# Four GNN layers on eight cores: row b_t issued second, key rows copied part by part, leaky step by head, and the last graph's output in two banks

## The chip, the cores and the metric

One Trainium2 chip, all 8 NeuronCores (cores 0 to 3 are one die, 4 to 7 the other). The batch of 32 graphs is split by fours; the cores don't talk to each other. The time is the device time of the slowest core in microseconds (us), the median of three runs.

## The reference

Each graph has 256 nodes with 128 features and a weighted 256 x 256 adjacency with 2 nonzero entries per row in the mean. All is float32. Each layer sees h = relu(layernorm(x)) and adds its result to x.

```python
# layer 0: two hops mixed by a gate; b_t is the bias of the gate
f_hom = (adj @ ((h @ theta) * norm)) * norm
gate = sigmoid(h @ W_t + b_t);  x = x + elu(gate * f_hom + (1 - gate) * (h @ W_h))
# layer 1: normalised Laplacian on layernorm(h), softplus; layer 2: adj @ h, 128 -> 512 -> 128, rmsnorm, silu
# layer 3: graph attention, 8 heads; then the output
feat = (h @ fc_w + fc_b).reshape(heads);  q = feat @ q_w + q_b;  k = feat @ k_w + k_b
masked = leaky_relu(q + k.T + (1 - adj) * -1e9, 0.01)
out = softmax(masked) @ feat
x = x + sigmoid(out.reshape(n, heads * dim) @ fp_w + fp_b + h)
```

## The kernel before, in words

Each core works on four graphs, p = 0 to 3. A graph's 256 rows are two halves r (or i, m) of 128 partitions. There is no scheduler: every engine has its instructions written out by hand in one fixed order, in which the graphs and layers are interleaved, and semaphores tie the engines together. An instruction that waits holds back everything behind it on its engine.

*Start.* SyncE (SP) issues the loads of x and A of all four graphs, then the small weights. ScalarE (ACT) issues theta (L505), loads its table of Ln and Exp (L521), issues W_h (L508), W_t (L511) and W_self (L518), computes the first layernorm's deviation (`log_var(0,0)`, L546; `rstd(0,0)`, L550), and only then issues b_t (`load_b_t`, L513, the DMA at L515) into row 0 of the zeroed tile `bt_pad`. `project(p, r)` (L1653) multiplies the transposed rows `ht` by the three weights side by side and adds ones x `bt_pad`; its first call waits for all four loads (`i_proj`, L1655) and for `relu_ht0(0)` (L552, L554), which writes `ht`. `hop0(0)` (L1671) is the first product with the adjacency; its matmuls are written by `mm` (L1575), with the names ps_s<-y,AT. TensorE (PE) fills free places with `keep_warm`, a product of the identity with itself into `ps_o`.

*Keys.* Layer 3's logits are one matmul with 128 partitions of contraction: `qk_cols` holds the queries and keys of all heads in three bfloat16 parts (high at partitions 0 to 15, mid at 32 to 47, low at 64 to 79), and `key_rows` the keys as rows. `logits_high` (ACT, L635) writes the high part (C_QK), then VectorE (DVE) computes the rest (`logits_rest`, L1254), the mid part (`logits_mid`, L1259) and the low part (`logits_low`, L1263, `qk_split` = 3). `keys(p)` on SP (L304) waits for `qk_split` = 3 and then issues three copies SBUF to SBUF of 4 KB, one per part, all by the helper at L265. `scores(p, 0, 0)` (L1768) waits for all of them.

*Attention.* A unit is two heads of one graph; there are 16 (four per graph), in a ring of four tiles S. `scores` (PE) -> `row_minimum` (DVE, L1280: adds the mask, writes S, keeps the minimum) -> `leaky` (DVE, L1285: the small `nm` at L1290, then one instruction over all 1024 columns of S at L1293, `leaky_ready`) -> four `exp` (ACT, L678, one per head and row half k, of which only the one with k = 0 waits for `leaky_ready`) -> `reciprocal` (DVE) -> `normalise` (POOL, L428; the last two units on DVE) -> `turn_weights` (PE, L1794) -> `et_evac` (ACT or DVE) -> `attend(p, u, j)` (PE, L1798, matmuls at L1810), which adds both heads' products for both row halves i into the one bank `ps_o`.

*End.* After the last `attend`, for each graph: `final_in` (DVE, L1320, L1324) adds the bank to ZH, `final_sigmoid` (ACT, L692, L694), `final_out` (DVE, L1326, L1328) adds the residual, `store` (SP, L315) writes 128 KB to HBM. `final_in(3)` waits for all of graph 3's products. `ps_x[3]`, the bank that graph 3 used in the layers before, is free by then.

Of the kernel before, what the change touches and what calls it, by code (L numbers as in the profile page):

```python
# [14 lines left out]
def four_layer_gnn_kernel(nc, x, adj, theta, w_h, w_t, b_t, gamma, beta, w_self, w_neigh, epsilon,  # L15
# [40 lines left out]
    with ctx:  # L56
# [128 lines left out]
        feature_banks = [[ps_t, ps_o]] + [banks[::-1] for banks in layer_banks[1:]]  # L185
        turn_banks = [[ps_t, ps_t]] + [[ps_t, ps_x[0]]] * 3
        prep_bank = ps_t


        i_proj = sem("i_proj")  # L190
# [72 lines left out]
        def _(sp):  # L263
# [40 lines left out]
            def keys(p):  # L304

                sp.wait_ge(p_rows, p % 2 + 1)
                sp.wait_ge(qk_split[p], 3)
                if p >= 2:

                    sp.wait_ge(scored, 2 * UNITS * (p - 1))  # L310
                for part in range(3):
                    load(key_rows[p % 2][ROWS + part:ROWS + part + 1, :, :],
                         qk_cols[p][GROUP * part + HEADS:GROUP * part + 2 * HEADS, :], keys_ready[p])

            def store(p):  # L315
                sp.wait_ge(result_ready, p + 1)
                load(out_v[p], x_in[p][:, :, :], stored)

            for i in range(2):
                mark_rows(i)  # L320
            for p in range(GRAPHS):
                keys(p)
            for p in range(GRAPHS):
                store(p)
            sp.wait_ge(stored, LOADED * GRAPHS)

        @block.gpsimd
        def _(pool):
            def prep_const():
                pool.memset(bt_pad[:, :], 0.0)  # L330
                pool.memset(ident[:, :], 0.0).then_inc(p_const, 1)
                pool.memset(ones[:, :], 1.0)
                pool.memset(ones_bf[:, :], 1.0).then_inc(p_pick, 1)
                pool.wait_ge(p_const, 1)
                pool.affine_select(out=ident[:, :], in_=ident[:, :], compare_op=ALU.not_equal, fill=1.0,  # L335
                                   base=0, pattern=[[-1, P]], channel_multiplier=1).then_inc(p_const, 1)

# [165 lines left out]
        def _(act):  # L503
            def load_theta():
                act.dma_start(w_proj[:, 0:D], theta).then_inc(i_proj, LOADED)  # L505
# [166 lines left out]
            def exp(p, u, k):  # L672

                n = UNITS * p + u
                if k == 0:
                    act.wait_ge(leaky_ready, n + 1)
                scores_ = S[n % RING][:, k // 2, k % 2, :]
                ins = act.activation(scores_, scores_, ACT.Exp, bias=nm[n % RING][:, k:k + 1], scale=-1.0,  # L678
                                     accum_out=sm[n % RING][:, k:k + 1])
                if k == 3:  # L680
                    ins.then_inc(exp_ready, 1)
# [10 lines left out]
            def final_sigmoid(p):  # L692
                act.wait_ge(z_final, p + 1)
                act.activation(ZH[p][:, :, :], ZH[p][:, :, :], ACT.Sigmoid).then_inc(sigmoid_ready, 1)  # L694

            load_theta()
            table_log_exp()
            load_w_h()
            load_w_t()
            load_w_self()  # L700
            log_var(0, 0)
            rstd(0, 0)
            load_b_t()
            adj_evac(0)
            relu_ht0(0)
            degree_logs(0)
# [252 lines left out]
            et_evac(3, 3, 0)  # L959
            final_sigmoid(1)  # L960
            final_sigmoid(2)
            final_sigmoid(3)

        @block.vector
        def _(dve):
# [319 lines left out]
            def leaky(p, u):  # L1285

                n = UNITS * p + u
                b = n % RING
                dve.wait_ge(minimum_ready, 2 * n + 2)
                dve.scalar_tensor_tensor(out=nm[b][:, :], in0=mx[b][:, :], scalar=SLOPE, in1=mx[b][:, :],  # L1290
                                         op0=ALU.mult, op1=ALU.min)
                flat = S[b][:, :, :, :].rearrange("p j i n -> p (j i n)")
                dve.scalar_tensor_tensor(out=flat, in0=flat, scalar=SLOPE, in1=flat, op0=ALU.mult, op1=ALU.min)\  # L1293
                    .then_inc(leaky_ready, 1)

            def reciprocal(p, u):
                n = UNITS * p + u
# [22 lines left out]
            def final_in(p):  # L1320
                dve.wait_ge(bias_added[p], 2)
                dve.wait_ge(attended, 2 * UNITS * (p + 1))
                flat = ZH[p][:, :, :].rearrange("p r d -> p (r d)")
                dve.tensor_tensor(flat, ps_o[:, 0:R * D], flat, ALU.add).then_inc(z_final, 1)  # L1324

            def final_out(p):  # L1326
                dve.wait_ge(sigmoid_ready, p + 1)
# [238 lines left out]
            et_evac(3, 3, 1)  # L1566
            final_out(1)
            final_out(2)
            final_in(3)
            final_out(3)  # L1570

        @block.tensor
        def _(pe):
# [224 lines left out]
            def attend(p, u, j):  # L1798

                n = 2 * (UNITS * p + u) + j  # L1800
                h = 2 * u + j
                pe.wait_ge(et_ready[j], UNITS * p + u + 1)
                if u == 0 and j == 0:
                    pe.wait_ge(g_taken[p], 2 * R)
                    if p > 0:

                        pe.wait_ge(z_final, p)
                for i in range(HALVES):
                    for m in range(HALVES):
                        last = pe.matmul(ps_o[:, i * D:(i + 1) * D], ET[j][:, m, i * P:(i + 1) * P], G[p][:, m, h, :],  # L1810
                                         start=(h == 0 and i == 0 and m == 0),
                                         stop=(h == HEADS - 1 and m == HALVES - 1), skip_group_check=True)
                last.then_inc(attended, 1)


            pe.wait_ge(p_const, 2)
            keep_warm(1)
            keep_warm(1)
            keep_warm(1)
# [250 lines left out]
```

## Time and profile before

| | |
|---|---|
| median of 3 runs | 141.55 us (141.18 to 142.17) |
| the profiled execution's own time | 141.37 us |
| its span, first to last instruction of the slowest core (core 3) | 139.5 us |
| spans of the eight cores | 135.3 to 139.5 us |
| busy share of core 3's span | PE 91%, DVE 82%, ACT 81%, POOL 58% |

The profile tells of one execution, in us from the first instruction; matmuls are pipelined, so a busy TensorE isn't one at its peak. 1.87 us of the 141.37 lie outside the span.

### The profile page before, as it was taken

How to read it: one execution, taken by the hardware profiler on the slowest of the kernel's cores; microseconds unless marked ns; L12 is line 12 of the kernel's file. 1: busy time of each engine (PE TensorE's matmuls, PEld its weight loads, DVE VectorE, ACT ScalarE, POOL GpSimd, SP SyncE). 2: the span in 40 equal slices, each digit the busy share in tenths (PEclk: the TensorE clock that was granted, in tenths of full speed). 3: DMA queues.
4: the chain of work that ended last, by engine and by line, in shares of the span. 5: the costliest groups of instructions: out<-in, count | busy, mean ns of one | idle time of the engine just before them, and what ended most of it. 6: DMA issues, size and time to landing. Idle time of an engine off the chain costs nothing.

```text
span 139.5 us, 3056 instructions; the slowest of 8 cores (135.3 to 139.5 us)
## 1 busy us (share of the span) xinstructions
PE 127.4 (91%) x895; PEld 112.6 (81%) x895; DVE 114.2 (82%) x496; ACT 112.8 (81%) x342; POOL 81.6 (58%) x125
## 2 busy tenths in 40 slices
PE   4759999999899999699899799998999999999990
PEld 4747778888799979588688798896889998999980
DVE  0472499999998799889999988998889988849842
ACT  3153799977779997698998989999998998998931
POOL 8920455065558227970294479799998988982000
PEclk9999999999999999999999999999999999999999
DMA  3898760000000000000000000000000000000013
GB/s 76 236 261 107 264 171 5 2 6 0 0 5 0 2 0 0 6 5 2 0 2 0 8 0 0 0 0 8 0 0 4 5 5 0 0 0 5 0 48 102
DMA packets 6765, 4.66 MB, mean 33 GB/s; under 512 B 697, under 2 KB 6366, under 8 KB 6750
## 3 DMA queue, kind: packets, MB, share of 16 engines
q1 hardware_dynamic: 6172, 4.22, 11.7%
q10 hardware_dynamic: 578, 0.26, 0.8%
q8 instruction: 7, 0.11, 0.3%
q14 instruction: 8, 0.07, 0.2%
HBM read 3.88 MB, written 0.52 MB: 32 GB/s over the span
## 4 chain that ended last, share of the span: by engine, by line
PE 54%; DVE 22%; DMA 10%; ACT 5%; issue 4%; SPq 3%; DVEq 0%
PE ps_o L1810 19%; PE ps_s L1575 10%; PE ps_x L1575 10%; PE ps_t L1794 5%; DMA bt_pad<-L_gnn_b_t_dram 4%; DMA key_rows<-qk_cols 4%; PE ps_x L1794 3%; PE ps_t L1575 3%; SPq L265 3%; DVE st L1065 2%; DMA x_in<-x_dram 2%; DVE S L1280 2%; DVE S L1293 2%; PE ps_o L1575 1%; DVE xn L1078 1%
## 5 line engine op out<-in xcount | busy, mean ns | idle before, releaser
L428 POOL TENSOR_SCALAR S<-S,rc 128x256 f32<-128x256 f32 x56 | 35.1, 642 | 12.4 <-DVE rc L1299 12.3
L1810 PE MATMUL ps_o<-G,ET 128*128 128x128 f32 x256 | 33.6, 276 | 0.0
L678 ACT ACTIVATE S<-S,nm 128x256 f32<-128x256 f32 x64 | 32.0, 504 | 1.5 <-DVE S L1293 1.5
L1810 PEld LDWEIGHTS ps_o<-G,ET 128*128 128x128 f32 x256 | 31.7, 192 | 0.9 <-issue 0.3
L1280 DVE CUSTOM_DVE_ANT_0 S<-ps_s,A 128x256 f32<-128x256 f32 x64 | 24.1, 418 | 2.4 <-issue 2.2
L1293 DVE SCALAR_TENSOR_TENSOR S<-S 128x1024 f32<-128x1024 f32 x16 | 19.4, 1212 | 0.0
L1575 PE MATMUL ps_s<-key_rows,qk_cols 128*128 128x512 bf16 x32 | 12.1, 384 | 2.6 <-DMA key_rows<-qk_cols 2.6
L1575 PE MATMUL ps_o<-ident 128*128 128x128 f32 x62 | 11.8, 324 | 1.8 <-POOL ident L335 1.8
L689 ACT ACTIVATE ET<-ps_t 128x512 f32<-128x512 f32 x20 | 11.8, 592 | 2.0 <-PE ps_t L1794 1.3
L678 ACT ACTIVATION_READ_ACCUMULATOR S<-S,nm 128x1 f32 x64 | 12.4, 194 | 0.0
L1575 PEld LDWEIGHTS ps_o<-ident 128*128 128x128 f32 x62 | 10.7, 236 | 2.1 <-POOL ident L335 1.8
L1794 PE MATMUL ps_t<-ident,S 128*128 128x128 f32 x80 | 12.0, 273 | 0.0
L1794 PEld LDWEIGHTS ps_t<-ident,S 128*128 128x128 f32 x80 | 9.6, 141 | 0.5
L388 POOL TENSOR_SCALAR xn<-x_in,mv,rs 128x128 f32<-128x128 f32 x4 | 3.5, 882 | 9.9 <-ACT rs L550 9.9
L1575 PEld LDWEIGHTS ps_s<-key_rows,qk_cols 128*128 128x128 bf16 x32 | 3.0, 97 | 5.9 <-DMA key_rows<-qk_cols 3.2
L1794 PE MATMUL ps_x<-ident,S 128*128 128x128 f32 x48 | 7.2, 273 | 0.0
L644 ACT ACTIVATE G<-ps_x 128x512 f32<-128x512 f32 x12 | 7.0, 586 | 0.0
L1575 PE MATMUL ps_x<-y,AT 128*128 128x128 f32 x48 | 6.7, 282 | 0.1
L521 ACT ACT_TABLE_LOAD x4 | 5.1, 1283 | 1.3 <-PEq L2059 1.2
L1575 PEld LDWEIGHTS ps_x<-y,AT 128*128 128x128 f32 x48 | 5.8, 191 | 0.3 <-ACT y L665 0.2
L1794 PEld LDWEIGHTS ps_x<-ident,S 128*128 128x128 f32 x48 | 5.8, 141 | 0.3
L1575 PE MATMUL ps_x<-w_high,zt_high 128*128 128x512 f32 x12 | 6.0, 502 | 0.0
(253 smaller groups left out, 350.4 us busy)
## 6 DMA issues: line engine op xcount, KB each, us to landing
A<-adj_dram SPq DMA_DIRECT2D x4, 256.0 KB, 6.7
x_in<-x_dram SPq DMA_DIRECT2D x4, 128.0 KB, 6.2
w_sb<-L_gnn_W_dram SPq DMA_DIRECT2D x2, 256.0 KB, 6.0
G<-L_gnn_fc_w_dram SPq DMA_DIRECT2D x1, 512.0 KB, 8.5
G<-L_gnn_fp_w_dram SPq DMA_DIRECT2D x1, 512.0 KB, 9.1
out_dram<-x_in SPq DMA_DIRECT2D x4, 128.0 KB, 1.9
rmsw_rows<-L_gnn_rms_weight_dram SPq DMA_DIRECT2D x1, 256.0 KB, 8.1
key_rows<-ones_bf SPq DMA_DIRECT2D x16, 1.5 KB
```

Source lines behind the costliest of these rows:

```text
L265: sp.dma_start(dst, src).then_inc(semaphore, LOADED)
L388: last = pool.tensor_scalar(xn[p][:, r, :], src[:, r, :], mv[p][:, r, 0:1], rs[p][:, r:r + 1], ALU.subtract, ALU.mult)
L428: last = pool.tensor_scalar(weights, weights, rc[n % RING][:, k:k + 1], 1.0, ALU.mult, ALU.mult)
L521: act.preload_act_table_set("natural_log_exp_and_others")
L644: act.activation(G[p][:, k // 2, 4 * (k % 2):4 * (k % 2) + 4, :].rearrange("p h d -> p (h d)"), feature_banks[p][k % 2][:, :], ACT.Copy).t ...
L678: ins = act.activation(scores_, scores_, ACT.Exp, bias=nm[n % RING][:, k:k + 1], scale=-1.0, accum_out=sm[n % RING][:, k:k + 1])
L689: act.activation(ET[j][:, :, :].rearrange("p a n -> p (a n)"), turn_banks[p][j][:, :], ACT.Copy)\
L1280: last = dve.tensor_tensor_reduce(S[n % RING][:, j, i, :], ps_s[i][:, j * N:(j + 1) * N], A[p][:, i, :], 1.0, 3e38, ALU.add, ALU.min, mx[n ...
L1293: dve.scalar_tensor_tensor(out=flat, in0=flat, scalar=SLOPE, in1=flat, op0=ALU.mult, op1=ALU.min)\
L1575: return pe.matmul(dst, left, right, start=start, stop=stop)
L1794: last = pe.transpose(turn_banks[p][j][:, m * N + i * P:m * N + (i + 1) * P], S[n % RING][:, j, i, m * P:(m + 1) * P], ident[:, :])
L1810: last = pe.matmul(ps_o[:, i * D:(i + 1) * D], ET[j][:, m, i * P:(i + 1) * P], G[p][:, m, h, :], start=(h == 0 and i == 0 and m == 0), sto ...
```

## The change

1. `load_b_t` is issued right after theta, and the table load after all five weight loads. The memset of `bt_pad` has a semaphore step of its own (`p_const`), by which the two other waits on it go up by one.
2. `keys(p)` issues the high part when it is written (C_QK), the mid part at `qk_split` 2 and the low part at 3.
3. `leaky` handles each head's 512 columns in an instruction of its own, and each of the four `exp` waits for its head.
4. Graph 3's row half 1 is summed in `last_bank = ps_x[3]`, half 0 in `ps_o` as before. The last `attend` signals after half 0 too. Sum, sigmoid, residual and store of graph 3 are each done by half (128 x 128 in place of 128 x 256, 64 KB in place of 128 KB).

```diff
@@ SyncE
             def keys(p):
                 sp.wait_ge(p_rows, p % 2 + 1)
-                sp.wait_ge(qk_split[p], 3)
+                sp.wait_ge(columns_ready[p], C_QK)
...
                 for part in range(3):
+                    if part > 0:
+                        sp.wait_ge(qk_split[p], part + 1)
                     load(key_rows[p % 2][ROWS + part:ROWS + part + 1, :, :],
                          qk_cols[p][GROUP * part + HEADS:GROUP * part + 2 * HEADS, :], keys_ready[p])
+            def store_half(r):
+                sp.wait_ge(result_ready, GRAPHS + r)
+                load(out_v[GRAPHS - 1][:, r, :], x_in[GRAPHS - 1][:, r, :], stored)
@@ GpSimd
-                pool.memset(bt_pad[:, :], 0.0)
+                pool.memset(bt_pad[:, :], 0.0).then_inc(p_const, 1)
...
-                pool.wait_ge(p_const, 1)
+                pool.wait_ge(p_const, 2)
@@ ScalarE
-                if k == 0:
-                    act.wait_ge(leaky_ready, n + 1)
+                act.wait_ge(leaky_ready, 2 * n + k // 2 + 1)
...
+            def sigmoid_half(r):
+                act.wait_ge(z_final, GRAPHS + r)
+                act.activation(ZH[GRAPHS - 1][:, r, :], ZH[GRAPHS - 1][:, r, :], ACT.Sigmoid).then_inc(sigmoid_ready, 1)
             load_theta()
-            table_log_exp()
+            load_b_t()
             load_w_h()
             load_w_t()
             load_w_self()
+            table_log_exp()
             log_var(0, 0)
             rstd(0, 0)
-            load_b_t()
...
-            final_sigmoid(3)
+            sigmoid_half(0)
+            sigmoid_half(1)
@@ VectorE
-                flat = S[b][:, :, :, :].rearrange("p j i n -> p (j i n)")
-                dve.scalar_tensor_tensor(out=flat, in0=flat, scalar=SLOPE, in1=flat, op0=ALU.mult, op1=ALU.min)\
-                    .then_inc(leaky_ready, 1)
+                for j in range(2):
+                    flat = S[b][:, j, :, :].rearrange("p i n -> p (i n)")
+                    dve.scalar_tensor_tensor(out=flat, in0=flat, scalar=SLOPE, in1=flat, op0=ALU.mult, op1=ALU.min)\
+                        .then_inc(leaky_ready, 1)
...
+            def in_half(r):
+                dve.wait_ge(bias_added[GRAPHS - 1], 2)
+                dve.wait_ge(attended, 2 * UNITS * GRAPHS + r)
+                dve.tensor_tensor(ZH[GRAPHS - 1][:, r, :], (ps_o, last_bank)[r][:, 0:D], ZH[GRAPHS - 1][:, r, :], ALU.add)\
+                    .then_inc(z_final, 1)
+            def out_half(r):
+                dve.wait_ge(sigmoid_ready, GRAPHS + r)
+                dve.tensor_tensor(x_in[GRAPHS - 1][:, r, :], XH[GRAPHS - 1][:, r, :], ZH[GRAPHS - 1][:, r, :], ALU.add)\
+                    .then_inc(result_ready, 1)
...
-            final_in(3)
-            final_out(3)
+            in_half(0)
+            in_half(1)
+            out_half(0)
+            out_half(1)
@@ TensorE, attend
                 for i in range(HALVES):
+                    apart = p == GRAPHS - 1 and i == 1
+                    dst = last_bank[:, 0:D] if apart else ps_o[:, i * D:(i + 1) * D]
                     for m in range(HALVES):
-                        last = pe.matmul(ps_o[:, i * D:(i + 1) * D], ET[j][:, m, i * P:(i + 1) * P], G[p][:, m, h, :],
-                                         start=(h == 0 and i == 0 and m == 0),
+                        last = pe.matmul(dst, ET[j][:, m, i * P:(i + 1) * P], G[p][:, m, h, :],
+                                         start=(h == 0 and m == 0 and (i == 0 or apart)),
                                          stop=(h == HEADS - 1 and m == HALVES - 1), skip_group_check=True)
+                    if i == 0 and n == 2 * UNITS * GRAPHS - 1:
+                        last.then_inc(attended, 1)
                 last.then_inc(attended, 1)
```

## Rows read from the trace of the kernel before

**Rows 1.** Timeline of TensorE, start of `hop0(0)`: core 3, then core 4.
```profile
15.80 1.16 PE L1575 MATMUL ps_s<-y,AT 128*128 128x128 f32 x8
...
11.55 1.16 PE L1575 MATMUL ps_s<-y,AT 128*128 128x128 f32 x8
```

**Rows 2.** The same view, first `project`: cores 3, 7 and 4; idle before in brackets.
```profile
10.27 1.65 PE L1575 MATMUL ps_s<-w_proj,ht 128*128 128x384 f32 x2 [1.54 <-DMA bt_pad<-L_gnn_b_t_dram]
...
9.29 1.65 PE L1575 MATMUL ps_s<-w_proj,ht 128*128 128x384 f32 x2 [0.51 <-DMA bt_pad<-L_gnn_b_t_dram]
...
8.21 0.90 PE L1575 MATMUL ps_s<-w_proj,ht 128*128 128x384 f32 x2 [0.44 <-DMA bt_pad<-L_gnn_b_t_dram]
```

**Rows 3.** Windows of core 1: stretch, length, busy by engine, granted clock, DMA, GB/s.
```profile
10.00:12.00 2.00, 2.00 (x7) 1.40 (x7) 1.46 (x8) 0.38 (x2) 0.00 (x0) 0.50 1.08 159
```

**Rows 4.** Timeline of ScalarE and its queue, core 3, first 9 us.
```profile
1.21 1.28 ACT L521 ACT_TABLE_LOAD   x1 [1.21 <-PEq L2059]
...
2.24 0.48 ACTq L518 DMA_DIRECT2D w_self_sb<-L_gnn_W_self_dram  x1
4.46 0.30 ACT L546 ACTIVATE lv<-mv,ln_guard 128x2 f32<-128x2 f32 x1 [1.96 <-DVE mv L1072]
...
8.63 0.39 ACT L554 ACTIVATE ht<-ps_s 128x256 f32<-128x256 f32 x1
```

**Rows 5.** b_t in core 3's chain; W_self among its DMA issues, last number us to landing.
```profile
4.79 5.43 DMA bt_pad<-L_gnn_b_t_dram
...
w_self_sb<-L_gnn_W_self_dram ACTq DMA_DIRECT2D x1, 64.0 KB, 6.2
```

**Rows 6.** The chain that ended last, core 3, at graph 0's keys.
```profile
55.90 0.69 SPq L265
...
57.31 1.80 DMA key_rows<-qk_cols
```

**Rows 7.** Timeline of TensorE, core 3: first `scores` of graphs 0, 1 and 2.
```profile
59.16 0.60 PE L1575 MATMUL ps_s<-key_rows,qk_cols 128*128 128x512 bf16 x2 [1.15 <-DMA key_rows<-qk_cols]
...
78.65 0.39 PE L1575 MATMUL ps_s<-key_rows,qk_cols 128*128 128x512 bf16 x1 [0.85 <-DMA key_rows<-qk_cols]
...
96.61 0.39 PE L1575 MATMUL ps_s<-key_rows,qk_cols 128*128 128x512 bf16 x1 [0.57 <-DMA key_rows<-qk_cols]
```

**Rows 8.** Windows of core 3: length, then busy PE, PEld, DVE, ACT, POOL, clock.
```profile
60.00:79.00 19.00, 17.55 (x117) 14.77 (x117) 18.74 (x73) 17.58 (x42) 9.44 (x15) 1.00 0.01 2
79.00:97.00 18.00, 17.43 (x136) 15.59 (x135) 16.18 (x72) 17.47 (x58) 14.66 (x21) 1.00 0.01 3
```

**Rows 9.** Timeline of VectorE, core 3: unit 0's leaky and what follows; then a group of four.
```profile
61.97 1.21 DVE L1293 SCALAR_TENSOR_TENSOR S<-S 128x1024 f32<-128x1024 f32 x1
63.11 0.28 DVE L1209 TENSOR_SCALAR h_rows<-xn 128x256 f32<-128x256 f32 x1
...
L1189 DVE SCALAR_TENSOR_TENSOR pre<-pre,X 128x256 f32<-128x256 f32 x4 | 1.7, 421 | 0.2
```

**Rows 10.** Timeline of ScalarE, core 3: `exp(1,2,3)`, `exp(1,3,0)` (which waits) and `exp(1,3,1)`.
```profile
97.75 0.50 ACT L678 ACTIVATE S<-S,nm 128x256 f32<-128x256 f32 x1
...
98.25 0.49 ACT L678 ACTIVATE S<-S,nm 128x256 f32<-128x256 f32 x1
...
98.74 0.49 ACT L678 ACTIVATE S<-S,nm 128x256 f32<-128x256 f32 x1
```

**Rows 11.** The end of core 3's chain, then the four stores' us from issue to landing.
```profile
133.90 1.95 PE ps_o L1810 x16
...
135.94 0.44 DVE ZH L1324
136.40 0.43 ACT ZH L694
136.85 0.43 DVE x_in L1328
...
DMA to landing us min/median/max: 1.8/1.9/2.1
```

More of the change, by code:

```diff
@@ L187, in four_layer_gnn_kernel @@
         prep_bank = ps_t
+        last_bank = ps_x[3]
         i_proj = sem("i_proj")
@@ L322, in _ @@
                 keys(p)
-            for p in range(GRAPHS):
+            for p in range(GRAPHS - 1):
                 store(p)
-            sp.wait_ge(stored, LOADED * GRAPHS)
+            for r in range(R):
+                store_half(r)
+            sp.wait_ge(stored, LOADED * (GRAPHS - 1 + R))
         @block.gpsimd
@@ L1808, in attend @@
                 for i in range(HALVES):
+                    apart = p == GRAPHS - 1 and i == 1
+                    dst = last_bank[:, 0:D] if apart else ps_o[:, i * D:(i + 1) * D]
                     for m in range(HALVES):
-                        last = pe.matmul(ps_o[:, i * D:(i + 1) * D], ET[j][:, m, i * P:(i + 1) * P], G[p][:, m, h, :],
-                                         start=(h == 0 and i == 0 and m == 0),
+                        last = pe.matmul(dst, ET[j][:, m, i * P:(i + 1) * P], G[p][:, m, h, :],
+                                         start=(h == 0 and m == 0 and (i == 0 or apart)),
                                          stop=(h == HEADS - 1 and m == HALVES - 1), skip_group_check=True)
+                    if i == 0 and n == 2 * UNITS * GRAPHS - 1:
+                        last.then_inc(attended, 1)
                 last.then_inc(attended, 1)
-            pe.wait_ge(p_const, 2)
+            pe.wait_ge(p_const, 3)
             keep_warm(1)
```

## The prediction

> **What bounds the kernel now.** I read the spans of all cores first: they lie 4.2 us apart, from 135.3 (core 4) to 139.5 us (core 3), though all cores do the same work, and the time is that of the slowest. So I asked for TensorE's timeline of each core and looked for the place where they part. It is the start. `hop0(0)` begins at 15.80 us on core 3 and at 11.55 on core 4 [rows 1]. Span less this start is 139.5 - 15.80 = 123.7 and 135.3 - 11.55 = 123.75, and it is 123.7 to 123.8 on all eight (first and last stand in the rows). Whatever makes `hop0(0)` earlier on the slowest core makes the end earlier by as much, at least down to 11.55, and no load that comes later than this stands against it.
>
> What makes it late is in the row of the first `project` [rows 2]: on core 3 TensorE sat idle for 1.54 us until b_t had landed, and the product began at 10.27; core 7 waited 0.51, core 4 0.44, and the other five longer than core 7. b_t was issued at 4.79 and took 5.43 us to land [rows 5], as it stands behind ScalarE's first layernorm. From there to `hop0(0)` core 3 needs 15.80 - 10.27 = 5.53 us, core 4 only 11.55 - 8.21 = 3.34 [rows 1, 2]: the same instructions, the first pair of matmuls 1.65 against 0.90 us long. TensorE has two clock levels, 1.2 and 2.4 GHz. On core 1, which had run fast before its wait for b_t, the granted clock then reads 0.50, the lower one [rows 3]. On core 3 the record reads 1.00 throughout, but its durations are those of the lower level, after keep-warm products and two waits.
>
> Then I read the chain of waits and TensorE's timeline after that. TensorE is the bound from graph 0's scores to the last `attend`. In two windows of 19 and 18 us it is busy 17.55 and 17.43 us, ScalarE 17.58 and 17.47, VectorE 18.74 and 16.18 [rows 8]; from 97 to 135.9 us it has no idle row at all. Its idle time is at four places, three of which are waits for the key rows: 1.15, 0.85 and 0.57 us [rows 7]. After the last `attend` come 3.65 us in which TensorE does nothing: sum, sigmoid, residual, store [rows 11].
>
> **b_t second: the start.** The ACT queue issues a load each 0.5 us (W_self, the fourth, at 2.24 [rows 4]). b_t will be issued at about 1.25, W_h, W_t and W_self half a us later than now. W_t gets the slot of W_self, which took 6.2 us and landed at 8.4 [rows 4, 5]; so the weights are there by about 8.4, and b_t before that. The table load of 1.28 us [rows 4] moves from 1.21 to about 3.25 and ends at 4.55, where `log_var(0,0)` starts at 4.46: 0.1 us late, hidden by the wait for A, as the transposes of graph 0 wait for A longer than for the layernorm. If that cover were gone, it would cost this 0.1. SP's and POOL's queues keep their order; `bt_pad`'s step on the semaphore is at the end of a memset that POOL does anyway, at nothing.
>
> What is late next is `ht`, ready at 8.63 + 0.39 = 9.02 [rows 4]. `project(0,0)` then starts at 9.08 in place of 10.27: 1.2 us. The rest hangs on the clock. The idle stretch ahead of it shrinks from 1.54 us to about 0.4, the length of core 4's 0.44, and core 4 was at the upper level from there on. With the 5.53 us of the lower level `hop0(0)` starts at 14.6, with the 3.34 of the upper at 12.4. The gain is between 1.2 and 3.4 us. The slowest of eight cores sets the time, so I go nearer to the lower level: 13.6, a gain of 2.2.
>
> The Trainium skill (TensorE: Matmul & The Clock Gate, Part 1) says that the array's clock is halved by default, that sustained activity releases it and idling brings it back. The 0.50 in the window of core 1 agrees with it [rows 3]. By this rule alone the upper level would be kept on the cores that fell during their wait; the slowest core isn't one of them, and no row shows when it would rise.
>
> **Keys part by part.** Now the three issues go back to back after the low part: 55.90, and the third at 57.31, which lands 1.80 us later [rows 6]. An issue takes 0.69 us of SP, and the next follows. After the change the high part is issued when ScalarE has written it, the mid part right after `logits_mid`, and the low part at 55.90 or when the queue is free, about 56.1: 1.2 us earlier in graph 0 and up to 1.4 in the others, where high and mid lie further ahead. Nothing else is queued on SP then but graph 3's keys and the stores; the early wait holds up none. What TensorE can take is the idle time of the rows: at most 1.15 + 0.85 + 0.57 = 2.6 us [rows 7], and 3.2 with the fourth place (19.00 - 17.55 and 18.00 - 17.43, and the 1.15 ahead of both windows [rows 7, 8]). Graph 3's keys are not waited for.
>
> **Leaky by head.** One instruction takes 1212 ns alone; the next starts 63.11 - 61.97 = 1.14 us after it; the same operation on 256 columns takes 421 ns [rows 9]. (1212 - 421) / 768 = 1.03 ns per column, so 1024 columns are 1.055 us, and an instruction costs 0.08 beside its columns in a queue (1.14 less these), 0.16 by its whole duration. 16 more instructions: 1.3 to 2.5 us of VectorE; I take 1.3, as they stand in a full queue. A duration for 512 columns isn't in the trace; by the same line it is 0.68 us. It pays back in latency: where ScalarE waits for leaky, the first two `exp` of a unit can start half an instruction earlier. I count nothing for that. The waits of the other `exp` cost nothing: `exp(1,3,0)`, which has one, starts 0.50 after its predecessor, and the next, without one, 0.49 after it [rows 10].
>
> The Trainium skill (VectorE: DVE Perf Modes, on the errata of SBUF-source operations) gives a fixed cost of 58 cycles per VectorE instruction and measured some 150, and advises against small tiles. By its larger figure an estimate is 16 x 0.16 = 2.5 us of VectorE, by the smaller 1.0; the 0.08 of the row is near the smaller.
>
> **The middle as a sum.** 2.6 us from the keys. Up to graph 2's scores nine leakies have run, 9 x 0.08 = 0.7 us on VectorE, which has 0.26 us idle in the first window [rows 8], so that stays: 1.9. From 79 to 97 us ScalarE is idle for 0.53 us only and can't follow TensorE through all of it; its later waits for leaky give some back. I take 1.5. The ends: 3.2 (all of TensorE's idle time), and a loss of 1.3, or 2.5 at the whole duration, if VectorE set the pace from beginning to end.
>
> **The end by halves.** Half 0 is complete 0.45 us before half 1 (half of an `attend`), and its sum, sigmoid and residual run while half 1's are waiting or behind it. Half 1 goes from 135.85 through three operations of 0.44, 0.43 and 0.43 us, now of 128 columns in place of 256. A VectorE operation shrinks by 128 x 1.03 ns = 0.13, ScalarE's by some 0.1: 0.4 together. SP has finished the issue of half 0 (about 0.4 us) when half 1 comes. The store takes 1.8 to 2.1 us [rows 11]; half the bytes may save up to 0.1. The second bank costs no instruction. I take 0.45, between 0.2 (the two issues or halves collide) and 0.6.
>
> **Sum.** 141.37 - 2.2 - 1.5 - 0.45 = 137.2 against the profiled execution; the median shown lies 0.2 above it, so 137.4 us.
>
> **The rivals.**
> - *The clock stays low on the slowest core.* For: on core 7 a wait of 0.51 us was enough to keep the lower level [rows 2]. Against: core 4 with 0.44. The start then gives 1.2: 138.4 us. Chance 0.2.
> - *The keys are early, but the middle gains nothing*, because ScalarE has no idle time to give and VectorE has more to do. For: rows 8. Against: ScalarE's and VectorE's waits are partly for TensorE itself. 141.55 - 2.2 - 0.45 = 138.9 us. Chance 0.13.
> - *Everything is taken*: upper level everywhere and 2.6 from the middle: 141.55 - 3.4 - 2.6 - 0.45 = 135.1 us. Chance 0.07.
> - *The change doesn't do what it says at the start*: b_t is early, but W_t, half a us later in the queue, is now the last to land, after `ht`. If it landed 0.5 behind W_self's 8.4, at 8.9, nothing would be lost; at 9.6 the start would give 0.7 and the time be 138.9. Chance 0.04.
> - *Slower*: each of the 48 `exp` that had no wait pays for one on ScalarE. Two waits ahead of the last sum cost 0.09 us (135.85 to 135.94), where one ahead of the sigmoid costs 0.02 [rows 11]. At 0.07 each that is 3.4 us of an engine idle for 0.53 in 18, so the keys give nothing: 141.55 - 1.2 - 0.45 + 3.4 = 143.3 us. It turns into a loss from 1.65 / 48 = 0.034 us per wait. Against it: rows 10, where the wait adds 0.01. Chance 0.03.
>
> **How the numbers follow.** The forecast has 0.53. The range 135.7 to 139.4 leaves out the case of everything taken, the slower one, and the outer parts of those in between, together under 0.2. A measurement of this kernel tells about 1% (1.4 us) from no change. Faster than 140.1 are all cases but the slower one and a small part of the second: 0.94; within 1%: 0.04; slower: 0.02.
>
> **What the profile after would show.** If right: on the slowest core `hop0(0)` before 14.6 us and b_t no longer the releaser of `project(0,0)`; span less this start near 121.8; idle rows at the first scores of graphs 0 to 2 gone or under 0.3 us, the three key issues apart; 32 leaky instructions of about 0.68 us; under 3.3 us from the last `attend` to the span's end. Wrong: a start still above 15 us, or span less start at 123 or more, would take away a term each; ScalarE's `exp` more than 0.5 us apart would be the slower case.

## The result and the profile after

| | before | after |
|---|---|---|
| median | 141.56 us (141.18 to 142.17, 4 runs) | 137.27 us (136.69 to 138.06, 4 runs) |
| ratio, with its 95% interval | | 0.9709 [0.963, 0.9788] |
| the profiled execution, its span | 141.37, 139.5 us | 136.69, 134.4 us |
| spans of the eight cores | 135.3 to 139.5 us | 133.3 to 134.4 us |

The kernel is 4.3 us faster. The ratios, here and below, leave out executions in which one die ran longer than the other at a lower clock, so they need not be the quotients of the medians. I read the spans of all cores first, as before the change.

```profile
core 3: 133.5 us, clock 1.000
core 4: 134.4 us, clock 0.998
...
core 6: 133.3 us, clock 1.000
```

The cores lay 4.2 us apart and now lie 1.1 apart; core 4, the fastest before, is the slowest. TensorE's timeline from its first `project` to `hop0(0)` shows why, on core 4 and then on core 1:

```profile
8.23 0.91 PE L1602 MATMUL ps_s<-w_proj,ht 128*128 128x384 f32 x2 [0.51 <-DMA w_proj<-L_gnn_W_t_dram]
...
10.13 0.66 PE L1669 MATMUL ps_x<-ident,A 128*128 128x128 f32 x4 [0.76 <-DMA A<-adj_dram]
...
12.57 1.16 PE L1602 MATMUL ps_s<-y,AT 128*128 128x128 f32 x8
...
8.74 0.88 PE L1602 MATMUL ps_s<-w_proj,ht 128*128 128x384 f32 x2 [0.34 <-ACT ht L563]
...
12.06 1.16 PE L1602 MATMUL ps_s<-y,AT 128*128 128x128 f32 x8
```

`hop0(0)` starts at 12.57 on the slowest core where it started at 15.80 [rows 1]. b_t releases nobody any more. Two other things are late instead. On four cores (0, 3, 4 and 7) W_t is the last to land, on the other four (1, 2, 5 and 6) `ht` is last. And on core 4 the A of graph 1 comes 0.76 us too late behind it (0.51 on core 0, 0.32 on core 7). The two matmuls of the first `project` take 0.9 us together where they took 1.65 [rows 2]: the upper clock level. ScalarE's queue at the start, core 4:

```profile
1.20 0.52 ACTq L524 DMA_DIRECT2D bt_pad<-L_gnn_b_t_dram  x1
...
2.18 0.45 ACTq L520 DMA_DIRECT2D w_proj<-L_gnn_W_t_dram  x1
...
3.14 1.28 ACT L530 ACT_TABLE_LOAD   x1 [3.14 <-issue]
4.56 0.29 ACT L555 ACTIVATE lv<-mv,ln_guard 128x2 f32<-128x2 f32 x1
```

The table load moved as written down, and the first layernorm starts 0.10 us later (4.46 before [rows 4]).

Span less the start of `hop0(0)` is 134.4 - 12.57 = 121.8 us, and 121.8 to 122.1 on all eight cores (before 123.7 to 123.8). This difference, taken on each core, is the measure of what comes after the start within the span, and in the experiments it is far sharper than the time. It does not see the time outside the span, which changes too (below). All idle rows of TensorE on core 4 from graph 0's first scores to the end:

```profile
55.48 0.38 PE L1602 MATMUL ps_s<-key_rows,qk_cols 128*128 128x512 bf16 x1 [0.70 <-DMA key_rows<-qk_cols]
63.83 0.44 PE L1606 MATMUL ps_x<-ident,xn 128*128 128x128 f32 x2 [0.62 <-DVE xn L1091]
105.28 0.60 PE L1821 MATMUL ps_x<-ident,S 128*128 128x128 f32 x4 [0.35 <-DVE mx L1293]
```

Of the waits for keys [rows 7] those of graphs 1 and 2 are gone; graph 0's is down from 1.09 to 1.32 us before to 0.17 to 0.70 us, by core. New is a row at 105.28, where TensorE waits for VectorE; three of the eight cores have such a row, of 0.15 to 0.37 us. The page's groups of instructions, with busy time and mean ns:

```profile
L686 ACT ACTIVATE S<-S,nm 128x256 f32<-128x256 f32 x64 | 31.8, 499 | 0.3 <-DVE S L1307 0.2
...
L1307 DVE SCALAR_TENSOR_TENSOR S<-S 128x512 f32<-128x512 f32 x32 | 22.3, 736 | 0.0
```

Before, the same two groups were

```profile
L678 ACT ACTIVATE S<-S,nm 128x256 f32<-128x256 f32 x64 | 32.0, 504 | 1.5 <-DVE S L1293 1.5
...
L1293 DVE SCALAR_TENSOR_TENSOR S<-S 128x1024 f32<-128x1024 f32 x16 | 19.4, 1212 | 0.0
```

The `exp` are no longer than they were and wait 1.2 us less for leaky; leaky itself costs VectorE 2.9 us more. The end of the chain, core 4:

```profile
130.87 0.46 PE ps_x L1839 x4
...
131.42 0.30 DVE ZH L1343
...
131.75 0.32 ACT ZH L706
...
132.09 0.29 DVE x_in L1348
```

The three steps take 0.30, 0.32 and 0.29 us in place of 0.44, 0.43 and 0.43 [rows 11]. From the end of the last matmul to the end of the span it is 3.09 us (3.05 to 3.13 by core; before 3.65 to 3.82). The stores of 64 KB land in 1.6 us at the median by the DMA issues, those of 128 KB in 2.0.

The profiled executions close: 3.23 us from the start (15.80 to 12.57) and 1.87 from the rest (123.70 to 121.83), less 0.42 that lies outside the span (1.87 before, 2.29 after), are the 4.68 us between 141.37 and 136.69.

The part outside the span isn't noise. Time less the longest span is 1.79 to 1.89 us in every execution of the kernel before, with a median of 1.82, and 2.29 to 2.46 us in the four of the changed kernel, with a median of 2.37. So the change costs some 0.5 us there, which no row of the span shows.

### The profile page after: what moved, and what is told of

It reads as the page before. It is cut to its first block, busy times and chain, and to the rows that moved or that the text cites. A ratio compares the mean times of both kernels' runs of the same rounds, so it can differ in the third digit from the quotient of the medians.

```text
span 134.4 us, 3069 instructions; the slowest of 8 cores (133.3 to 134.4 us)
## 1 busy us (share of the span) xinstructions
PE 124.9 (93%) x887; PEld 110.9 (83%) x895; DVE 116.0 (86%) x514; ACT 112.6 (84%) x343; POOL 81.0 (60%) x125
## 4 chain that ended last, share of the span: by engine, by line
PE 63%; DVE 20%; DMA 6%; ACT 5%; issue 3%; SPq 1%; another core or an unknown queue 0%; DVEq 0%
PE ps_o L1839 19%; PE ps_x L1602 17%; PE ps_s L1602 7%; PE ps_t L1821 7%; DMA A<-adj_dram 6%; PE ps_x L1821 4%; PE ps_t L1602 3%; PE ps_x L1839 3%; DVE st L1078 2%; DVE S L1307 2%; PE ps_o L1602 2%; DVE S L1293 1%; DVE xn L1091 1%; DVE G L1241 1%; PE ps_x L1606 1%
## 5 line engine op out<-in xcount | busy, mean ns | idle before, releaser
L1839 PE MATMUL ps_o<-G,ET 128*128 128x128 f32 x224 | 30.3, 276 | 0.1
L1839 PEld LDWEIGHTS ps_o<-G,ET 128*128 128x128 f32 x224 | 28.2, 192 | 1.2 <-issue 0.5
L1307 DVE SCALAR_TENSOR_TENSOR S<-S 128x512 f32<-128x512 f32 x32 | 22.3, 736 | 0.0
L1602 PE MATMUL ps_s<-key_rows,qk_cols 128*128 128x512 bf16 x24 | 9.2, 384 | 0.7 <-DMA key_rows<-qk_cols 0.7
L1602 PEld LDWEIGHTS ps_x<-w_sb,G 128*128 128x128 f32 x48 | 5.6, 192 | 0.8 <-issue 0.8
L1602 PE MATMUL ps_x<-w_sb,G 128*128 128x128 f32 x48 | 6.1, 280 | 0.2
```

The costliest lines, as they stand in the source:

```text
L1602: return pe.matmul(dst, left, right, start=start, stop=stop)
L1839: last = pe.matmul(dst, ET[j][:, m, i * P:(i + 1) * P], G[p][:, m, h, :], start=(h == 0 and m == 0 and (i == 0 or apart)), stop=(h == HEAD ...
```

## The experiments

"Alone" is one edit put into the kernel before; "undone" is one edit taken out of the changed kernel. "Rest" is span less start of `hop0(0)`, the common value with its range over the cores; "end" is from the last matmul to the end of the span; both are read from one profiled execution. "Outside" is time less the longest span, over all executions of the kernel. The ratio is to the kernel before as timed beside each run, whose median was 141.25 to 141.92 us.

| kernel | time, us | ratio to before | rest | end | outside |
|---|---|---|---|---|---|
| before | 141.56 | | 123.75 (123.67–123.80) | 3.65–3.82 | 1.79–1.89 |
| after | 137.27 | 0.9709 [0.963, 0.9788] | 121.9 (121.83–122.07) | 3.05–3.13 | 2.29–2.46 |
| e1_bt | 139.05 | 0.9802 [0.9747, 0.9858] | 123.8 (123.62–124.20) | 3.67–3.84 | 1.81–1.88 |
| e2_keys | 139.75 | 0.9863 [0.981, 0.9916] | 121.8 (121.62–121.98) | 3.67–3.75 | 1.81–1.88 |
| e3_leaky | 142.68 | 1.0073 [1.0036, 1.011] | 124.1 (124.02–124.30) | 3.65–3.84 | 2.08–2.16 |
| e4_end | 141.62 | 1.0011 [0.997, 1.0052] | 123.1 (123.00–123.28) | 3.06–3.22 | 1.98–2.07 |
| e5_noleaky | 136.67 | 0.9623 [0.9579, 0.9667] | 121.2 (121.04–121.57) | 3.09–3.18 | 1.96–2.01 |
| e6_warm | 139.90 | 0.986 [0.9805, 0.9915] | 123.7 (123.63–123.81) | 3.7 | 1.80–1.89 |
| e7_order | 137.18 | 0.9676 [0.9633, 0.9719] | 121.9 (121.85–122.05) | | 2.06–2.51 |
| e8_nokeys | 139.34 | one run, 0.982 | 123.5 (123.40–123.56) | 3.05–3.14 | 2.04 |
| e9_both | 136.84 | 0.961 [0.9558, 0.9663] | 121.15 (121.05–121.24) | | 2.03–2.07 |
| e10_best | 136.90 | 0.9657 [0.9599, 0.9715] | 121.1–121.8 | | 1.98–2.04 |
| e11_bt_warm | 139.25 | 0.9821 [0.9786, 0.9856] | 123.8 (one core 125.1) | | 1.82–1.88 |
| e12_port | 137.57 | one run, 0.974 | 121.5 (121.40–122.02) | 3.04–3.16 | 2.47 |

**e1_bt: b_t second, alone.**
```diff
             load_theta()
-            table_log_exp()
+            load_b_t()
...
             load_w_self()
+            table_log_exp()
             log_var(0, 0)
             rstd(0, 0)
-            load_b_t()
```


> The kernel before with the new place of b_t (and of the table load) alone. Theory: the start is worth 2.2 to 3.2 us by itself and all of it reaches the end, so 138.4 to 139.4 us, with the span less the start of hop0(0) still at 123.7 on every core, and most cores at the fast matmul spacing from project(0,0) on. Rival A (the clock stays low on the slowest core): 1.2 us, 140.3 us, with 5.5 us between project(0,0) and hop0(0) on the slowest core. Rival B (a later engine takes the gain back): span less start above 124.5.

2.7 us (141.75 to 139.05), and the rest unchanged: the whole gain lies in the start. `hop0(0)` starts at 11.20 to 12.18 us on the eight cores. This profiled execution is the fastest of the six (137.72 us); in the others the longest span is 137.0 to 137.7 us, which less the rest puts the slowest start, by estimate, at 13.2 to 13.9. Core 7 shows what is late instead:

```profile
8.10 0.91 PE L1575 MATMUL ps_s<-w_proj,ht 128*128 128x384 f32 x2 [1.55 <-DMA w_proj<-L_gnn_W_t_dram]
...
12.03 1.16 PE L1575 MATMUL ps_s<-y,AT 128*128 128x128 f32 x8
```

It waits for 1.55 us, as long as core 3 did before [rows 2], and yet stays at the upper level after it. So the length of the wait alone doesn't decide which level follows. The kernel before already shows it: its core 5 waited longest of all and kept the upper level, while core 7 had the lower one after 0.51 us [rows 2].

```profile
9.95 0.91 PE L1575 MATMUL ps_s<-w_proj,ht 128*128 128x384 f32 x2 [3.57 <-DMA bt_pad<-L_gnn_b_t_dram]
```

**e2_keys: keys part by part, alone.**
```diff
-                sp.wait_ge(qk_split[p], 3)
+                sp.wait_ge(columns_ready[p], C_QK)
...
                 for part in range(3):
+                    if part > 0:
+                        sp.wait_ge(qk_split[p], part + 1)
```


> The kernel before with the key rows part by part alone. Theory: the three waits of TensorE for the keys (1.15, 0.85, 0.57 us) go, the middle gains 1.9 to 2.3 us and span less start falls to 121.4 to 121.8; time 139.3 to 139.7. Rival C (ScalarE and VectorE take it back): the waits go but span less start falls by under 0.8; time about 141.

The rest falls by 1.95 us. TensorE's idle rows on core 3 from the first scores on include

```profile
59.31 0.60 PE L1577 MATMUL ps_s<-key_rows,qk_cols 128*128 128x512 bf16 x2 [0.23 <-DMA key_rows<-qk_cols]
...
67.95 0.44 PE L1581 MATMUL ps_x<-ident,xn 128*128 128x128 f32 x2 [0.53 <-DVE xn L1080]
```

and none at the scores of graphs 1 and 2.

**e3_leaky: leaky by head, alone.**
```diff
-                flat = S[b][:, :, :, :].rearrange("p j i n -> p (j i n)")
-                dve.scalar_tensor_tensor(out=flat, in0=flat, ...).then_inc(leaky_ready, 1)
+                for j in range(2):
+                    flat = S[b][:, j, :, :].rearrange("p i n -> p (i n)")
+                    dve.scalar_tensor_tensor(out=flat, in0=flat, ...).then_inc(leaky_ready, 1)
```


> The kernel before with leaky by head alone. Theory: 16 more instructions of VectorE cost 1.3 us of a queue that sets the pace up to graph 2's scores, so 0.5 to 0.9 us slower: span less start 124.2 to 124.6, time about 142.2. Rival D (the earlier exp pays it back or more): span less start 123.0 to 123.7, time 140.9 to 141.6.

The rest is 0.4 us longer on every core, and the time 0.7% longer (0.4% to 1.1%). The waits for keys are all there, with 1.15, 0.84 and 0.60 us on core 7, so VectorE may have slack there in which part of the cost disappears; that isn't tested. Another 0.3 us lie outside the span. And the split does what it is for: ScalarE's `exp` wait 0.2 us for leaky in place of 1.5,

```profile
L677 ACT ACTIVATE S<-S,nm 128x256 f32<-128x256 f32 x64 | 31.8, 501 | 0.2 <-DVE S L1293 0.2
```

yet the kernel is not faster for it.

**e4_end: the end by halves, alone.**
```diff
-            final_in(3)
-            final_out(3)
+            in_half(0)
+            in_half(1)
+            out_half(0)
+            out_half(1)
```
(with the second bank, the two sigmoids and the two stores)

> The kernel before with graph 3's output in two banks and by half alone. Theory: from the last matmul to the end of the span 3.07 us in place of 3.65, nothing else moves: 141.0 us, span less start 123.1. Rival E (the end is given back by the stores or the second bank): 141.5 us.

The time is inconclusive by itself: 0.6 us is less than what the starts of single executions differ by (`hop0(0)` at 16.80 us on the slowest core of its profile). By core it is plain: rest 123.1, end 3.06 to 3.22, both 0.6 us less than before. But 0.2 us of it come back outside the span (2.00 us at the median in place of 1.82), so some 0.4 are left by this account. The measured 141.62 us is not the expected 141.0, and lies nearer to rival E's 141.5; the interval of the ratio reaches down to 0.997, which is 0.4 us.

**e5_noleaky: leaky undone.**
```diff
-                act.wait_ge(leaky_ready, 2 * n + k // 2 + 1)
+                if k == 0:
+                    act.wait_ge(leaky_ready, n + 1)
...
-                for j in range(2):
-                    flat = S[b][:, j, :, :].rearrange("p i n -> p (i n)")
+                flat = S[b][:, :, :, :].rearrange("p j i n -> p (j i n)")
```


> The changed kernel with the leaky step undone (one instruction for both heads again). Theory: leaky by head is the one part that costs, and with the keys early VectorE sets the pace more than before, so this gains 0.4 to 0.8 us: span less start of hop0(0) 121.1 to 121.5 in place of 121.9, time about 136.7 where the changed kernel has 137.3. Rival D (with everything early the exp profit from the halves): span less start 121.9 or more.

The rest falls by 0.7 us to 121.2, with no overlap between the cores of the two kernels (121.04–121.57 against 121.83–122.07). Outside the span another 0.4 us go (1.98 in place of 2.37 at the median). The split is the one part of the change that lengthens the rest, and without it the kernel takes 136.67 us, less than both kernels given. The two times themselves don't settle it, since the intervals of their ratios overlap (from 0.963 to 0.9667); the difference is read from the rest, core by core, and from the time outside.

**e6_warm: the kernel before, b_t still late, with five more products of the identity ahead of `project(0,0)`.**
```diff
             keep_warm(1)
+            keep_warm(1)
+            keep_warm(1)
+            keep_warm(1)
+            keep_warm(1)
+            keep_warm(1)
             project(0, 0)
```


> The kernel before with five more keep-warm products ahead of project(0,0), in the stretch in which TensorE waits for b_t; b_t stays late. Theory: a good part of what b_t's early issue gives is the clock, so the cores that are fast before the wait stay fast: project(0,0) to hop0(0) 3.35 us on most cores in place of 5.0, and the slowest core gains 0.5 to 1.5 us: 140.3 to 141.2. Rival F (the clock isn't bound to the idle stretch): the slow cores still need 5.0 to 5.7 us and the time is 141.6 or, where b_t comes before the fillers end, worse.

1.8 us faster (141.68 to 139.90), more than the 0.5 to 1.5 expected, though `project(0,0)` starts as late as ever (8.90 to 10.78 us). Core 5:

```profile
6.69 1.50 PE L1575 MATMUL ps_o<-ident 128*128 128x128 f32 x12
...
9.94 0.91 PE L1575 MATMUL ps_s<-w_proj,ht 128*128 128x384 f32 x2 [1.75 <-DMA bt_pad<-L_gnn_b_t_dram]
...
13.29 1.16 PE L1575 MATMUL ps_s<-y,AT 128*128 128x128 f32 x8
```

From the first `project` to `hop0(0)` it is 3.25 to 3.49 us on all eight cores; before the change it was 3.34 to 5.73, over 5 us on five cores, and in the profiles of e2_keys, e3_leaky and e4_end, whose start is that of the kernel before, it is 4.8 us or more on four or five. So the clock level, with no load earlier, is worth 1.8 us where b_t is late. It isn't a share to be taken off the 2.7 us of e1_bt, as the two overlap: with b_t early, fillers add nothing (e11_bt_warm, below).

**e7_order: b_t fourth, W_self behind the first layernorm.**
```diff
             load_theta()
-            load_b_t()
             load_w_h()
             load_w_t()
-            load_w_self()
+            load_b_t()
             table_log_exp()
...
             rstd(0, 0)
+            load_w_self()
```


> The changed kernel with theta, W_h, W_t, b_t ahead of the table load and W_self behind rstd(0,0). Theory: in the changed kernel W_t is the last to land on four of eight cores (up to 1.56 us of waiting); a slot earlier it lands 0.3 to 0.5 us earlier, and without W_self ahead of it the second A too, so project(0,0) starts with ht on most cores; the time falls by 0.1 to 0.4 us to about 137.0. Rival G (the landing is set by the bytes of SP's loads, not by the slot): no difference, W_t or b_t still releases project(0,0).

W_t and b_t are no longer the releaser on any core: `ht` is on seven, and the eighth has no wait. So rival G is out. But the time is 137.18 us, the same, and the slowest start is at 13.45. From `project` to `hop0(0)` it takes up to 4.53 us on some cores: what is won on W_t is less than what the clock and A leave open.

**e8_nokeys: keys undone.**
```diff
-                sp.wait_ge(columns_ready[p], C_QK)
+                sp.wait_ge(qk_split[p], 3)
...
-                    if part > 0:
-                        sp.wait_ge(qk_split[p], part + 1)
```


> The changed kernel with the keys' copies back in one piece, one look. By the parts measured alone (leaky +0.4, end -0.6 on 123.75) span less start is 123.5; the changed kernel has 121.9, so the keys would be worth 1.6 beside the split leaky and 1.95 without it. Theory: leaky's price rises when the keys are early, because TensorE has no wait left in which VectorE's extra time hides. Rival: the missing 0.35 us lies between leaky and the end or the start; then span less start is 123.8 or more.

The rest is 123.5 us. e1_bt, e3_leaky and e4_end added up give 123.75 + 0.4 - 0.6 = 123.55, so those parts don't touch each other. With the keys the sum is 123.55 - 1.95 = 121.6, and 121.9 was measured: keys and split leaky take 0.3 us from one another.

**e9_both: e7_order with leaky undone.**
```diff
-                for j in range(2):
+                flat = S[b][:, :, :, :].rearrange("p j i n -> p (j i n)")
```


> The changed kernel with the leaky step undone and the loads in the order of e7_order. Theory: both gains add, 136.3 to 136.6 us, span less start 121.1 to 121.5. Rival: as e5_noleaky.

Rest 121.15, time 136.84: no gain beside e5_noleaky, and not the 136.3 to 136.6 expected. On its slowest cores 5.0 us lie between `project` and `hop0(0)`.

**e10_best and e11_bt_warm: two more fillers ahead of `project(0,0)`, in e5_noleaky and in e1_bt.**
```diff
             keep_warm(1)
+            keep_warm(1)
+            keep_warm(1)
             project(0, 0)
```


> The changed kernel without the leaky split and with two more keep-warm products ahead of project(0,0), in the 0.34 to 0.85 us in which TensorE waits for ht. Theory: no core falls to the lower level, project(0,0) to hop0(0) is 3.3 to 3.6 us on all cores, so the slowest start falls from about 13.4 to 12.6: 136.0 us, faster than the 136.7 without them. Rival H: on cores still at the lower level the fillers last 0.43 us each and push project(0,0) back by up to 0.5 us, so that nothing is gained: 136.7 or more.

> The kernel before with b_t second (as e1_bt, 139.05 us) and the two fillers. Theory: with b_t early the slowest core's remaining 0.5 to 1 us of low clock goes: 138.2 to 138.6 us. Rival H: 139.0 or more. With e6_warm (139.9, fillers alone) it tells how much of b_t's gain is the clock and how much the load.

Neither gains: 136.90 against 136.67, and 139.25 against 139.05. Core 2 of e10_best shows why:

```profile
8.22 1.49 PE L1602 MATMUL ps_o<-ident 128*128 128x128 f32 x6
...
9.50 1.49 PE L1602 MATMUL ps_s<-w_proj,ht 128*128 128x384 f32 x2
```

Where the start runs at the lower level anyway, six products, 1.49 us together, stand in front of a `project` whose `ht` is ready at 8.84, and it starts at 9.50 with its own 1.49 us at the lower level. Once the wait is short, the fillers gain nothing.

**e12_port: the changed kernel without GpSimd's addition of the last bias.** Looking at the leaky halves one by one I found two pairs out of 16 that take 1.82 us and not 1.28, at the same places on all cores (around 95 and 115 us). In the changed kernel (core 4) VectorE's row and GpSimd's row beside it are

```profile
95.19 1.82 DVE L1307 SCALAR_TENSOR_TENSOR S<-S 128x512 f32<-128x512 f32 x2
```

```profile
95.22 1.23 POOL L428 TENSOR_TENSOR ZH<-ZH,bfin_rows 128x256 f32<-128x256 f32 x1
```

and in e5_noleaky, where leaky is whole (core 4 too),

```profile
94.90 1.21 DVE L1307 SCALAR_TENSOR_TENSOR S<-S 128x1024 f32<-128x1024 f32 x1
```

```profile
94.93 1.77 POOL L428 TENSOR_TENSOR ZH<-ZH,bfin_rows 128x256 f32<-128x256 f32 x1
```

The same 0.54 us stands once on the one engine and once on the other. So I took GpSimd's operation away:

```diff
-                pool.tensor_tensor(ZH[p][:, :, :], ZH[p][:, :, :], bfin_rows[...], ALU.add).then_inc(bias_added[p], 1)
+                pool.memset(fence_p[:, :], 0.0).then_inc(bias_added[p], 1)
```


> The changed kernel, in which GpSimd's addition of the bias to ZH (one TENSOR_TENSOR of 128x256 per graph, four in all) is replaced by a memset of one column of an unused tile, so the final bias is left out of the output. Theory P (the second leaky half waits until a GpSimd operation that got in between the halves is done): in the changed kernel the two pairs of leaky halves that take 1.82 us (at 95.2 and 115.8 us on core 4) are those beside this addition (1.23 us, from 95.22 and from 115.81). Without it both take 1.28 us, or at most 1.6 if the following normalise gets in; the pair at 57.7 (1.70, beside GpSimd's mask operation) and that at 79.6 (1.58, beside a normalise) stay. The group's sum falls from 22.3 by 0.5 to 1.1 us. Theory Q (VectorE's halves are long for a reason of its own, by place in the schedule): two pairs stay at 1.82 and the sum at 22.3. Span less start of hop0(0), which is 121.9 now: P 121.4 to 121.9, as a part of VectorE's delay is on the path; Q 121.9.

VectorE's row at this place, and the group of all halves, both on core 4:

```profile
94.65 1.28 DVE L1307 SCALAR_TENSOR_TENSOR S<-S 128x512 f32<-128x512 f32 x2
```

```profile
L1307 DVE SCALAR_TENSOR_TENSOR S<-S 128x512 f32<-128x512 f32 x32 | 21.2, 701 | 0.0
```

Both long pairs are gone (1.28 us each), the two others stay at 1.70 and 1.58 beside GpSimd's mask and a `normalise`, and the group falls from 22.3 to 21.2 us on this core, the 2 x 0.54 of the two pairs. The rest is 121.5, 0.4 us less (on core 5 it is 122.0, as before). Theory Q has fallen. The 0.4 is an upper bound of what these two pairs cost, since the kernel also spares GpSimd the addition.

The Trainium skill (SBUF — State Buffer, on the two separate sides) calls the port pair of VectorE and GpSimd an exclusive lock that a VectorE operation with two SBUF inputs holds for the whole instruction, against a GpSimd operation that reads SBUF. The four rows agree with it: GpSimd's addition, issued 0.03 us after a whole leaky, ends at 96.70, which is 1.21 and some 0.6 us after the leaky's start. Between two halves it gets in after the first, ends at 96.45, and VectorE's second half ends another 0.56 us later.

## Why the prediction held, and where its terms did not

The forecast of 137.4 us and the measured 137.27 are close, but in part by luck: the start gave more than its term and the middle less, and the sum had no term for the 0.5 us that the change adds outside the span.

**The start: 2.2 predicted.** Measured alone 2.7 us, in the profiled executions 3.2; and 141.56 - 137.27 = 4.3, less the 1.85 of the rest and with the 0.5 outside put back, leaves about 3.0. The mechanism was right: `project` earlier by a little more than 1 us, and the clock. I went "nearer to the lower level" for the clock, to a slowest start of 13.6. In the profiled execution it was at 12.57, near the 12.4 of the upper level, but that execution is the fastest of four. By their longest spans (134.4, 135.6, 135.4 and 134.4 us) less the rest of 121.9, an estimate of the slowest starts is 12.5, 13.7, 13.5 and 12.5. So the upper level on all cores comes in some executions and my 13.6 in others. e6_warm shows what the level alone is worth with b_t late: 1.8 us. The rival in which the clock stays low is not what happened in the profile after, but it isn't gone for good: in e12_port, which has the same start, core 1 needs 4.93 us from `project` to `hop0(0)`, and its clock, two windows of 2 us (the granted clock is the third number from the end), reads

```profile
10.00:12.00 2.00, 2.00 (x8) 1.62 (x7) 1.28 (x7) 0.97 (x4) 0.00 (x0) 0.50 1.08 187
12.00:14.00 2.00, 1.91 (x14) 1.47 (x13) 0.80 (x7) 1.73 (x10) 0.19 (x1) 1.00 0.71 83
```

That core ended last, at 135.1 us where the median core had 133.4. What decides this level on a single core and execution stays open: a wait of 1.55 us did not bring it down (e1_bt, core 7), nor one of 3.57 (the kernel before, core 5), and core 2 of e10_best was at the lower level with no wait at all.

**"What is late next is `ht`".** True on four cores of eight. On the other four it is W_t. The weights came no later than I had counted (`project` starts at 7.89 to 8.23 us on these cores, where I had 8.4 for W_t); it was `ht` that came sooner than the 9.02 of the one core that I had read it from [rows 4], which was the latest of the eight even before the change (7.08 to 9.02 us). The failed step is that one core's time for `ht` stood for all. It costs nothing that can be measured: e7_order takes W_t out of the way and has the same time. The rival in which W_t lands at 9.6 and takes 1.5 us away didn't come. That A of graph 1 would be the next wait, on cores 0, 4 and 7, was in none of my cases.

**Keys: 2.6 us, less what VectorE can't give.** Alone 1.95, beside the split leaky 1.55 to 1.6 (123.5 to 121.9). The idle time of the three rows was the right place. It was not all to be had: graph 0's wait didn't go but became 0.17 to 0.70. On core 3 the low part is still written last, from 51.24 to 51.67, and its copy lies in the chain as

```profile
51.91 2.28 DMA key_rows<-qk_cols
```

where the last copy took 1.80 us before [rows 6]. The three issues of graph 0 don't come apart either: on core 3 they follow each other from 50.45 to 52.54 us. My line "gone or under 0.3 us" missed for graph 0 on six of eight cores.

**Leaky: 1.3 us of VectorE, 0.7 up to graph 2's scores, and nothing lost elsewhere.** Measured 2.9 us of VectorE; 0.4 us of the rest alone and 0.7 beside early keys; and 0.3 to 0.4 us outside the span, for which the prediction had no term. The part that I had priced was right: a pair and what follows now take 63.17 - 61.97 = 1.20 us where one instruction took 1.14 [rows 9], so 0.06 us each, and 0.68 us for 512 columns was exact at the median. The failed step was that a half is a half in duration: where GpSimd gets in between the halves, the second one takes up to 1.2 us (the profile's view by line gives 672/680/1215 ns as least, median and most). On core 4 four pairs of 16 are long, by 0.54 + 0.54 + 0.42 + 0.30 = 1.8 us together; with 16 x 0.06 = 1.0 that is 2.8 of the 2.9. For the first two, e12_port shows the cause. The other two stand beside other GpSimd operations, but no run took those away.

What the split was to win, ScalarE's earlier `exp`, was counted at nothing, and in the changed kernel nothing of it is left to win: with leaky whole and the keys early ScalarE's idle time before its `exp` is 0.3 to 0.4 us (e5_noleaky, e2_keys), the same as with the split. Each edit alone takes away the 1.2 us of waits for leaky, the keys in e2_keys and the split in e3_leaky, so together they do it only once.

**The middle together:** predicted 1.5, measured 1.87 - 0.6 = 1.25. Too much from the keys and too little for leaky cancelled in part. My sum let only the 0.26 us of VectorE's idle time in the first window stand against the nine leakies up to graph 2's scores, and left out the 1.82 us of the second (18.00 - 16.18 [rows 8]); e3_leaky lost 0.4 us and not 0.7. The rival in which the middle gains nothing didn't come (e2_keys alone gains 1.95), nor the one in which everything is taken.

**The end: 0.45 predicted,** 0.6 measured within the span, the upper bound, and about 0.4 with the 0.2 us that it costs outside. The three operations give 0.14 + 0.11 + 0.14 = 0.39, as worked out; the other 0.2 is the store, whose half of the bytes lands in 1.6 us where the least before was 1.8 [rows 11]; I had allowed up to 0.1. So the size within the span was too small by 0.15, and the cost outside, which was in no term, took it back.

**Outside the span: nothing predicted,** 0.5 us longer measured. The split of leaky (2.11 us at the median of e3_leaky) and the end by halves (2.00 in e4_end) add 0.3 and 0.2 to the 1.82 of the kernel before, b_t and the keys nothing (1.85 and 1.86). They need not simply add up: e8_nokeys, which has both, has 2.04 in its one execution. What these 0.5 us are made of stays open, since no view reaches outside the span.

**The slower rival,** a price on each of the 48 added waits of `exp`: mean 499 ns after and 504 before, so nothing.

## What to carry to other kernels

Take a mark that all cores pass, here `hop0(0)`, and split each core's span there: the part behind it was the same to 0.13 us on the eight cores before the change and to 0.24 after it (0.7 at worst in the experiments, but for one core of e11_bt_warm that stood out by 1.3), and the 0.6 us of e4_end can be read from one profile where twelve timed runs leave them unclear. But look at time less span as well, as a change can cost there. An idle stretch of TensorE at the start can cost twice, by itself and by the clock level after it, so look for the load that is issued late because it stands behind computation in a queue. And before a VectorE instruction with two SBUF operands is split, look at what GpSimd is about to start: the gap between the halves lets it in.

## What the runs showed of the hardware that was not expected

- GpSimd's addition of 128x256 takes 0.72 us alone, 1.23 us when it gets in between two halves of leaky, and 1.77 behind a whole one; the pair of halves takes 1.28 or 1.82 us. Both rows and e12_port show the exchange.
- The record of the granted clock isn't enough at the start. Core 3 of the kernel before reads 1.00 while its `project` pair takes 1.65 us, as on core 7 and not as on core 4 with 0.90 [rows 2]. The duration of a known instruction told the level where the record didn't.
- With five fillers of the identity ahead of the wait no core had a slow stretch from `project` on (3.25 to 3.49 us to `hop0(0)`), core 5 after an idle stretch of 1.75 us (e6_warm). Two with a short wait gave nothing (e10_best, e11_bt_warm).
- Three copies of 4 KB issued as their parts became ready shorten graph 0's wait by 0.6 to 1.0 us, each core against itself, less than the 1.2 us of issue time taken away; on core 3 the last one landed in 2.28 us and not in 1.80.
- Time less the longest span is 2.08 to 2.16 us with leaky by head alone (e3_leaky) and 1.98 to 2.07 with the end by halves alone (e4_end), where the kernel before has 1.79 to 1.89: an edit can cost outside the span of instructions. The cause is open.
